# A transformer layer on 8 cores: normalising by scalar_tensor_tensor, four copies moved to another queue, and a new order of steps

### What is the reference?

```python
def _layernorm(x, axis=-1, eps=1e-05):
    m = jnp.mean(x, axis=axis, keepdims=True)
    v = jnp.var(x, axis=axis, keepdims=True)
    return (x - m) / jnp.sqrt(v + eps)

# x (4, 1024, 256), 16 heads of 128, all float32
def attn(x, W_K, W_Q, W_V, W_O):
    k = jnp.einsum('ihd,bpd->biph', W_K, x)
    q = jnp.einsum('ihd,bpd->biph', W_Q, x)
    v = jnp.einsum('ihd,bpd->biph', W_V, x)
    scores = jnp.einsum('biph,biqh->biqp', k, q)
    mask = jnp.tril(jnp.ones((pos, pos), dtype=x.dtype))
    masked = scores * mask - 1e10 * (1.0 - mask)
    attn = jax.nn.softmax(masked / jnp.sqrt(128.0), axis=-1)
    z = jnp.einsum('biqp,biph->biqh', attn, v)
    z_flat = jnp.transpose(z, (0, 2, 1, 3)).reshape(b, pos, -1)
    return jnp.einsum('df,bqf->bqd', W_O, z_flat)

def ffn(x, w1, w2, w3):      # bitlinear(x, w) = x @ quantize(w).T, quantize gives -1, 0 or 1
    return bitlinear(jax.nn.sigmoid(bitlinear(x, w1)) * bitlinear(x, w2), w3)

x = x + attn(_layernorm(x), ...)
x = x + ffn(_layernorm(x), ...)
```

### What does the change do?

Normalising becomes a scalar_tensor_tensor with rstd broadcast, in place of a tensor_scalar with two scalars. Head 0's last V step stands between its score tiles 1 and 2 on TensorE. Of head 1's sixteen copies GpSimd issues four and SyncE twelve (before, eight and eight). In each head both output projection steps stand one QK step later. At the end head 14's last half is evicted and projected before head 15's. Some other steps change places with a neighbour.

```diff
@@
-POOL_FROM, POOL_HEADS = 2, 2
+POOL_FROM = (2, 3)
+POOL_HEADS = len(POOL_FROM)
 PE_BEFORE = [
-    ("V", 0, 2), ("QK", 0, 1), ("QK", 0, 2), ("S", 0, 0), ("S", 0, 1), ("S", 0, 2), ("S", 0, 3), ("V", 0, 3), ("QK", 1, 0),
+    ("V", 0, 2), ("QK", 0, 1), ("QK", 0, 2), ("S", 0, 0), ("S", 0, 1), ("V", 0, 3), ("S", 0, 2), ("S", 0, 3), ("QK", 1, 0),
...
-    ("QK", 2, 0), ("QK", 2, 1), ("QK", 2, 2), ("V", 1, 3),
+    ("QK", 2, 0), ("QK", 2, 1), ("V", 1, 3), ("QK", 2, 2),
 PE_HEAD = [
-    ("QK", 1, 0), ("O", -2, 0), ("QK", 1, 1), ("O", -2, 1), ("QK", 1, 2), ("V", 0, 1),
+    ("QK", 1, 0), ("QK", 1, 1), ("O", -2, 0), ("QK", 1, 2), ("O", -2, 1), ("V", 0, 1),
 PE_AFTER = [
-    ("AV", 15, 4), ("AV", 15, 5), ("L", 4, 0), ("O", 15, 1), ("O", 14, 1), ("UP", 0, 0), ("UP", 0, 1), ("UP", 0, 2),
+    ("AV", 15, 4), ("AV", 15, 5), ("L", 4, 0), ("O", 14, 1), ("O", 15, 1), ("UP", 0, 0), ("UP", 0, 1), ("UP", 0, 2),
 ACT_BEFORE = [
-    ("V", 0, 2), ("QK", 0, 1), ("QK", 0, 2), ("S", 0, 0), ("S", 0, 1), ("W", 0, 2), ("S", 0, 2), ("W", 0, 3), ("V", 0, 3),
+    ("V", 0, 2), ("QK", 0, 1), ("QK", 0, 2), ("S", 0, 0), ("W", 0, 2), ("S", 0, 1), ("S", 0, 2), ("W", 0, 3), ("V", 0, 3),
...
-    ("QK", 2, 2), ("PH", 0, 2), ("V", 1, 3), ("PH", 0, 3), ("W", 1, 5),
+    ("V", 1, 3), ("QK", 2, 2), ("PH", 0, 2), ("PH", 0, 3), ("W", 1, 5),
 ACT_AFTER = [
-    ("T", 15, 5), ("SIG", 0, 0), ("AE", 15, 1), ("L", 4, 0), ("AE", 14, 1), ("UP", 0, 0), ("UP", 0, 1), ("UP", 0, 2),
-    ("HI", 0, 0), ("HI", 0, 1), ("UP", 0, 3), ("UP", 0, 4), ("HI", 0, 2), ("UP", 0, 5), ("HI", 0, 3), ("HI", 0, 4), ("L", 5, 0),
+    ("T", 15, 5), ("SIG", 0, 0), ("AE", 14, 1), ("AE", 15, 1), ("L", 4, 0), ("UP", 0, 0), ("UP", 0, 1), ("HI", 0, 0),
+    ("UP", 0, 2), ("HI", 0, 1), ("UP", 0, 3), ("UP", 0, 4), ("HI", 0, 2), ("UP", 0, 5), ("HI", 0, 3), ("HI", 0, 4), ("L", 5, 0),
 DVE_BEFORE = [
-    ("QK", 0, 2), ("S", 0, 1), ("TR", 0, 0), ("TR", 0, 1), ("S", 0, 2), ("S", 0, 3), ("TR", 0, 2), ("V", 0, 3), ("TR", 0, 3),
+    ("QK", 0, 2), ("S", 0, 1), ("TR", 0, 0), ("S", 0, 2), ("TR", 0, 1), ("S", 0, 3), ("TR", 0, 2), ("V", 0, 3), ("TR", 0, 3),
...
 DVE_HEAD = [
-    ("AE", -2, 0), ("V", 0, 0), ("R", 0, 0), ("QK", 1, 0), ("O", -2, 0), ("QK", 1, 1), ("O", -2, 1), ("QK", 1, 2),
+    ("AE", -2, 0), ("V", 0, 0), ("R", 0, 0), ("QK", 1, 0), ("QK", 1, 1), ("O", -2, 0), ("QK", 1, 2), ("O", -2, 1),
 DVE_AFTER = [
-    ("T", 15, 3), ("T", 15, 4), ("O", 14, 0), ("N", 4, 0), ("T", 15, 5), ("NA", 4, 0), ("AE", 15, 1), ("L", 4, 0),
-    ("AE", 14, 1), ("O", 15, 1), ("O", 14, 1), ("N", 5, 0), ("UP", 0, 0), ("UP", 0, 1), ("UP", 0, 2), ("NA", 5, 0),
+    ("T", 15, 3), ("T", 15, 4), ("O", 14, 0), ("N", 4, 0), ("T", 15, 5), ("NA", 4, 0), ("AE", 14, 1), ("AE", 15, 1),
+    ("L", 4, 0), ("O", 14, 1), ("O", 15, 1), ("UP", 0, 0), ("N", 5, 0), ("UP", 0, 1), ("HI", 0, 0), ("UP", 0, 2), ("HI", 0, 1),
+    ("NA", 5, 0), ("UP", 0, 3), ("UP", 0, 4), ("HI", 0, 2), ("HI", 0, 3), ("HI", 0, 4), ("L", 5, 0), ("UP", 0, 5), ("UP", 1, 0),
...
@@ def moves_at(n, b):
-            return 16 * NB * (NB * n - (NB - POOL_FROM if b < POOL_HEADS else 0))
+            return 16 * NB * (NB * n - (NB - POOL_FROM[b] if b < POOL_HEADS else 0))
@@ SyncE, GpSimd
-                for a in range(POOL_FROM if t < POOL_HEADS else NB):
+                for a in range(POOL_FROM[t] if t < POOL_HEADS else NB):
...
-                    for a in range(POOL_FROM, NB):
+                    for a in range(POOL_FROM[t], NB):
@@ VectorE
                     for b in range(LB):
-                        ve.tensor_scalar(normed[:, ln_blocks(h)[b], :], x[:, b0 + b, :], mean_var[:, at[b], 0:1], rstd[:, at[b]:at[b] + 1],
-                                         ALU.subtract, ALU.mult).then_inc(ln_normed[h], 1)
+                        ve.scalar_tensor_tensor(out=normed[:, ln_blocks(h)[b], :], in0=x[:, b0 + b, :], scalar=mean_var[:, at[b], 0:1],
+                                                in1=rstd[:, at[b]:at[b] + 1].to_broadcast([P, D]), op0=ALU.subtract,
+                                                op1=ALU.mult).then_inc(ln_normed[h], 1)
```

More of the change, by code:

```diff
@@ L420, in move @@
             eng.dma_start(turned[t % 2][c * BLK:(c + 1) * BLK, a * ROW:(a + 1) * ROW],
-                          probs[t % 2][a * BLK:(a + 1) * BLK, c * ROW:(c + 1) * ROW]).then_inc(moved_by_pool[t] if t < POOL_HEADS and a >= POOL_FROM else moved[t % 2], 16)
+                          probs[t % 2][a * BLK:(a + 1) * BLK, c * ROW:(c + 1) * ROW]).then_inc(moved_by_pool[t] if t < POOL_HEADS and a >= POOL_FROM[t] else moved[t % 2], 16)
         @block.sync
@@ L614, in _ @@
                         if h - 2 < POOL_HEADS:
-                            act.wait_ge(moved_by_pool[h - 2], 16 * NB * (NB - POOL_FROM))
+                            act.wait_ge(moved_by_pool[h - 2], 16 * NB * (NB - POOL_FROM[h - 2]))
                     act.wait_ge(s_max, s_at(h, i) + 1)
@@ L629, in _ @@
                         if h < POOL_HEADS:
-                            act.wait_ge(moved_by_pool[h], 16 * NB * (NB - POOL_FROM))
+                            act.wait_ge(moved_by_pool[h], 16 * NB * (NB - POOL_FROM[h]))
                         if h > 0:
```

### What does the profiler show before the change?

One profiled execution on the slowest core, in us unless ns is written; L12 is line 12 of the kernel. 1 busy time (PEld: TensorE's weight loads), 2 busy tenths in 40 slices (PEclk: granted clock), 3 DMA queues, 4 the chain that ended last, 5 costly groups with the idle time before them and its releaser, 6 DMA issues.

```text
span 292.8 us, 5274 instructions; the slowest of 8 cores (291.6 to 292.8 us)
## 1 busy us (share of the span) xinstructions
PE 282.7 (97%) x1776; PEld 255.1 (87%) x1776; DVE 218.5 (75%) x445; ACT 187.6 (64%) x363; POOL 187.6 (64%) x159
## 2 busy tenths in 40 slices
PE   7798999999999999999999999999999999899995
PEld 7777988788989998998989898999999989798994
DVE  4958688787786878686877777777868786576874
ACT  2357587868677666766767667667675657664452
POOL 3603849692909789796969697969697817281100
PEclk9999999999999999999999999999999999999999
DMA  6851655586745444546545354765252414200002
GB/s 147 252 149 37 163 126 149 126 236 151 213 116 127 112 105 131 132 118 188 135 129 127 99 123 129 178 157 125 72 134 71 113 47 113 67 2 1 2 0 72
DMA packets 19594, 34.23 MB, mean 117 GB/s; under 512 B 4592, under 2 KB 6640, under 8 KB 19568
## 3 DMA queue, kind: packets, MB, share of 16 engines
q1 hardware_dynamic: 19056, 32.59, 43.5%
q0 software_dynamic: 512, 1.31, 1.7%
HBM read 13.70 MB, written 0.52 MB: 49 GB/s over the span
## 4 chain that ended last, share of the span: by engine, by line
PE 86%; DVE 4%; POOL 4%; issue 3%; ACT 2%; DMA 1%; ACTq 0%; DVEq 0%; POOLq 0%
PE pj L791 44%; PE scores L791 17%; PE z_bank L905 16%; PE scores L937 4%; PE pj L947 2%; POOL probsT_lo L542 2%; PE scores L873 1%; PE z_bank L890 1%; POOL arena L420 1%; DMA arena<-xk 1%; DVE scores L725 1%; PE pj L858 1%; DVE arena L706 1%; ACT probs L623 1%; DVE stats L695 0%
## 5 line engine op out<-in xcount | busy, mean ns | idle before, releaser
L542 POOL TENSOR_TENSOR probsT_lo<-arena,probsT_hi 128x1024 fp32r<-128x1024 f32 (+3 forms) x60 | 92.2, 1566 | 54.0 <-ACT probsT_hi L634 54.0
L623 ACT ACTIVATE probs<-scores,neg_max 128x256 f32<-128x256 f32 (+3 forms) x60 | 47.7, 795 | 29.1 <-DVE neg_max L725 29.1
L725 DVE CUSTOM_DVE_ANT_0 scores<-scores,hidden_keys 128x256 f32<-128x256 f32 (+1 forms) x64 | 52.6, 825 | 14.0 <-PE scores L791 13.9
L734 DVE STREAM_TRANSPOSE probs<-probs 128x256 f32<-128x256 f32 (+3 forms) x60 | 50.6, 843 | 14.2 <-ACT probs L623 14.1
L634 ACT ACTIVATE probsT_hi<-arena 128x1024 fp32r<-128x1024 f32 (+3 forms) x60 | 42.3, 733 | 0.0
L791 PE MATMUL pj<-xT_hi,w_qk_hi 128*128 128x512 f32 x96 | 38.4, 400 | 0.5 <-POOL w_qk_lo L506 0.5
L791 PE MATMUL pj<-xT_lo,w_qk_hi 128*128 128x512 f32 x96 | 37.8, 394 | 0.0
L791 PE MATMUL pj<-xT_hi,w_qk_lo 128*128 128x512 f32 x96 | 37.4, 390 | 0.0
L791 PE MATMUL pj<-w_v_hi,xT_hi 128*128 128x256 f32 x128 | 36.3, 283 | 0.4 <-DVE xT_lo L676 0.3
L791 PE MATMUL pj<-w_v_hi,xT_lo 128*128 128x256 f32 x128 | 36.2, 283 | 0.0
L791 PE MATMUL pj<-w_v_lo,xT_hi 128*128 128x256 f32 x128 | 36.1, 282 | 0.0
(11 more groups left out here) (112 smaller groups left out, 696.9 us busy)
## 6 DMA issues: line engine op xcount, KB each, us to landing
arena<-probs SPq DMA_DIRECT2D x224, 80.0 KB, 2.1
raw_qkv<-wqkv SPq DMA_DIRECT2D x24, 256.0 KB, 3.8
raw_ff<-w SPq DMA_DIRECT2D x3, 704.0 KB, 6.8
raw_o<-wo SPq DMA_DIRECT2D x8, 256.0 KB, 3.3
raw_ff<-w SPq DMA_DIRECT2D x2, 640.0 KB, 6.2
arena<-probs POOLq DMA_DIRECT2D x16, 80.0 KB, 2.8
arena<-xk SPq DMA_DIRECT2D x4, 256.0 KB, 4.4
stream<-xq SPq DMA_DIRECT2D x1, 512.0 KB, 5.4
```

Source lines behind the costliest of these rows:

```text
L542: gp.tensor_tensor(turned_probs("lo", r), cells_of(turned[h % 2], r), turned_probs("hi", r).bitcast(f32), ALU.subtract).then_inc(pl_done, 1)
L623: sc.activation(cells_of(probs[h % 2][:, :], i), by_cell(src), ACT.Exp, bias=neg_max[:, h, i:i + 1], scale=-1.0, accum_out=row).then_inc(s ...
L725: ve.tensor_tensor_reduce(out=tile, in0=tile, in1=hidden_keys[:, S - keys_of(i):], scale=1.0, scalar=LARGEST, op0=ALU.add, op1=ALU.min, ac ...
L734: ve.transpose(own, own).then_inc(tr_done, 1)
```

### What were the times without the change?

| | before |
|---|---|
| time, median of 3 runs (lowest to highest) | 294.84 us (294.81 to 294.91) |
| the profiled execution's own time, its span | 294.59 us, 292.8 us |
| spans of the 8 cores | 291.6 to 292.8 us |
| TensorE busy (share of the span) | 282.7 us (97%) |
| VectorE busy | 218.5 us (75%) |
| ScalarE busy | 187.6 us (64%) |
| GpSimd busy | 187.6 us (64%) |
| granted TensorE clock, mean of a core | 0.998 to 1.000 |

### What was predicted before the run?

The prediction took TensorE to bound the kernel, with savings only where it waits at the two ends. Its terms of 0.5, 0.6, 0.5 and 0.9 us sum to 2.5 us: 294.84 becomes 292.3 us, between 291.2 and 294.3.

### Did it help?

Change in run time: -0.55%.

| | before | after |
|---|---|---|
| time, median of 8 runs each (lowest to highest) | 294.82 us (294.58 to 295.10) | 292.89 us (292.77 to 294.43) |
| the profiled execution's own time, its span | 294.59 us, 292.8 us | 292.90 us, 291.1 us |
| spans of the 8 cores | 291.6 to 292.8 us | 289.4 to 291.1 us |

The ratio is 0.9945, with a 95% interval of 0.9931 to 0.9959. The medians differ by 1.93 us (0.65%): faster, and inside the predicted range. Executions in which a whole die ran at a lower clock (three of the kernel before, taken beside the experiments, 311 to 328 us) are left out of every ratio.

The account below looks back on a forecast made before the run.

Parts of the forecast that it names:

- Its frame: Middle heads: TensorE is busy all 15.56 us of a head, so time can come only from its waits at the ends.
- The normalising as scalar_tensor_tensor: Start, VectorE's second pair of tiles: about 0.9 us instead of 1.76; about 0.9 us comes free, 0.5 us counted.
- V of head 0 between its score tiles: Head 0's scores: the V step fills TensorE's wait for the exponentials (0.7 us the longest of 0.9), saving 0.6 us.
- Four copies fewer on GpSimd: Near the start: GpSimd's weight split comes 2 us earlier and TensorE's 0.5 us wait for it goes, saving 0.5 us.
- Head 14's half first at the end: End: evicting and projecting head 14's half first hides the other's eviction, removing the wait for z_lo, saving 0.9 us.
- The way in which it might have become slower: Every head: later output projection makes TensorE wait 0.4 us in 12 full heads, 4.8 us, giving 297.1; chance of slower 0.05.

### Why was the prediction right, and wrong in its first step?

The prediction was 292.3 us; the time fell from 294.82 to 292.89 us, in the direction and in the range given, 0.6 us less far. That is about the 0.5 us of its first term, which gave nothing. Its frame held: TensorE is busy all through the middle heads (15.54 us of 15.54), and the change acts where TensorE waited, at the two ends. Its four terms fared differently. Below, "put back alone" means the changed kernel with that one part as it was before.

**The normalising as scalar_tensor_tensor: predicted 0.5 us, worth nothing, and rather a cost.** This is the step that failed. VectorE's second pair of tiles was slow (1.76 us) because GpSimd's subtraction of two SBUF tensors ran beside it; the prediction saw that subtraction in the rows and still counted on the other operation to take the time away. The new operation is held up just as well. On the slowest core the pair took 1.90 us, with GpSimd's 1.31 us subtraction begun 0.29 us after it, and 0.88 us on a core where GpSimd began when the pair was nearly over. With tensor_scalar put back alone the kernel took 292.49 us, no more than with the change (0.4 us less by the medians, with intervals that overlap), and still had tiles of 1.34 us. With the new operation kept and GpSimd's subtraction held back until the pair was done, no tile took more than 0.49 us on any core, and the kernel took 292.33 us. So the cause of the hold-up is the overlap, and which of these two operations meets it does not matter. The prediction took its price, 0.48 us a tile, from the same operation in the output sum. That one reads one of its two large inputs from PSUM and not both from SBUF, and beside GpSimd it is not held up: in the kernel before, all 64 of them took 0.47 to 0.48 us, also where GpSimd was busy all the while:

```profile
103.35 6.14 POOL L542 TENSOR_TENSOR probsT_lo<-arena,probsT_hi 128x1024 fp32r<-128x1024 f32 x4 [2.69 <-ACT probsT_hi L634]
...
104.96 0.87 DVE L754 SCALAR_TENSOR_TENSOR stream<-pj,row_rec,stream 128x256 f32<-128x256 f32 x2
```

The Trainium skill has a rule for this (SBUF — State Buffer, section "Who interferes with whom"): a VectorE instruction with two SBUF inputs contends with a GpSimd instruction that reads SBUF, and so does one in a two-port mode, and the later one is blocked for the whole of the other. By that rule a second tile that begins after GpSimd waits for it to end. On the slowest core the subtraction ends at 9.29 us and the pair at 9.59, which agrees, but for the 0.18 us by which the 0.30 us left is shorter than a whole tile of 0.48. The other order agrees too: on the cores where GpSimd's subtraction began while the second tile was running, the tile kept its 0.48 us and the subtraction took up to 1.58 us in place of 1.27. So who begins first decides who pays. Whether the tensor_scalar ran in a two-port mode no run here shows: at 0.41 us a tile it was hardly shorter than the 0.48 us of the other.

**V of head 0 between its score tiles: predicted 0.6 us, measured 0.61 at first and 0.46 net.** From head 0's first score matmul to head 1's TensorE took 11.42 us in place of 11.92, and a further 0.11 us came in the next stretch; the same lists cost 0.15 us one head later (with them put back, the stretch from head 2 to head 3 takes 13.37 us and not 13.52). With these lists put back alone the kernel took 293.32 us, 0.43 us more than with the change.

**Four copies fewer on GpSimd: predicted 0.5 us, measured 0.60 in its stretch (0.75 without the 0.15 just named), but by two parts of the change together.** This step had the wait right and its worth wrong: by themselves the copies only move the wait. That the number came near is partly luck. With them moved and the old order within a head, TensorE no longer waits for the split weights but 0.86 us for the lo part of z, which stands behind a 1.25 us transpose on VectorE, and the stretch from head 2 to head 3 takes 14.27 us (the kernel before: 14.12, or 14.27 with the 0.15 us that the lists of the start cost there). So the copies alone are worth about nothing, by this estimate. With the new order and the old copies TensorE reaches the weights sooner, waits 1.1 us for them, and the stretch takes 14.50. With both it takes 13.52. Together, the two parts gain 0.63 us by the stretches (0.75, less 0.32 in head 4's stretch, plus 0.2 over the full heads). Each put back alone takes all of that away or more: by the stretches 0.79 us for the copies and 0.63 for the order, by the medians 0.94 and 1.01 (293.83 and 293.90 us). The prediction priced the one wait that the profile showed, and not the one hidden behind it. It took the new order within a head for its greatest danger; in fact this term came only with it.

**Head 14's half first at the end: predicted 0.9 us, measured 1.20, of which 0.34 is given back.** The stretch from head 15's first score matmul to the first feed-forward matmul fell from 24.83 to 23.63 us: both waits for z's lo part went, and the profile counts them as 0.9 us from the modelled ends of the matmuls ahead, while the next matmuls start before such an end where nothing waits: from the start of the layer norm's transposes to the first feed-forward matmul it was 3.24 us (268.63 to 271.87) and is 2.04 (267.81 to 269.85). The stretch behind it grew from 17.60 to 17.94 us. It is 17.61 with the end's lists put back, so the new order brings all of that; in the new order, tensor_scalar in place of the longer operation takes 0.15 of it away (17.79 us). The traces point to the same hold-up as at the start, in the other direction. In the new order two of VectorE's subtractions with both inputs in SBUF run beside GpSimd's rstd for the second block of the layer norm, whose two instructions take 1.50 us and not 0.94. TensorE's transposes of that block began 6.09 us after the first feed-forward matmul and not 5.76, 0.15 us after their tiles were ready; before, the tiles had been ready 1.2 us ahead. So, by this estimate, without the 0.56 us the loss would be gone; this was not tried by itself. With the end's lists put back alone the kernel took 293.84 us, 0.95 us more (0.88 by the stretches): this is the largest part of the measured gain.

**The way in which it might have become slower**, a wait in each head by the ring of three banks (4.8 us in all), did not come. One such wait came, once, of 0.27 us, where the small matmul for the quantising limits takes a place in the ring in head 4's stretch: that stretch grew from 16.24 to 16.56 us and is 16.24 again with the old order. The full heads became 0.02 us shorter.

The main cause of the outcome is the order at the end, head 14's half before head 15's: of about 1.95 us by stages it gives 0.86 (1.20 less 0.34). The copies and the order within a head together give 0.63, and V between the score tiles 0.46. The new operation gives nothing: on the slowest core TensorE's first V matmul was 0.31 us later, 0.14 of it by the longer pair and 0.17 because x came later in that execution.

### What carries over to other kernels?

When two engines slow each other, look at what the other engine's instruction is and when it begins, and move that, before changing one's own operation: here a wait put in front of GpSimd's instruction took the hold-up away on all 8 cores, and the other instruction on VectorE on none. And when a price for an instruction is taken from another place in the kernel, look whether its inputs lie in the same memory there. A wait taken away is worth only as much as the next input of the same step allows; list when all of them come ready before pricing it. Two edits that each look small or harmful alone can be one improvement, so each has to be judged in the order of steps that it will run in.

### What did the runs show of the hardware?

- VectorE's scalar_tensor_tensor with one scalar broadcast along the row takes 0.48 us for 128x256 float32 tiles in SBUF, tensor_scalar with two scalars 0.41 us. Either takes 1.34 to 1.49 us when a 1.3 us GpSimd subtraction of two SBUF tensors is under way. A scalar_tensor_tensor with one of its two large inputs in PSUM keeps its 0.48 us beside GpSimd (in the kernel before none of 64 took more than 0.484 us, and many ran while GpSimd did).
- It goes the other way too. Where GpSimd's subtraction began while VectorE's tile was running, it took up to 1.58 us in place of 1.27 and the tile 0.48. At the end of the kernel GpSimd's add of 128x2 elements took 0.52 us and its power 0.98 us, while VectorE subtracted one SBUF tensor from another (0.41 us from 273.22, 0.42 from 273.89); before, and with the end's lists put back, they took 0.23 and 0.71 us. The start on core 1 of the kernel with the old order within a head, the end after, and the end before:

```profile
7.33 0.88 DVE L707 SCALAR_TENSOR_TENSOR arena<-arena,mean_var,rstd 128x256 f32<-128x256 f32 x2 [0.21 <-POOL rstd L537]
7.76 1.58 POOL L507 TENSOR_TENSOR w_v_lo<-raw_qkv,w_v_hi 128x512 fp32r<-128x512 f32 x1 [0.47 <-ACT w_v_hi L594]
```

```profile
273.20 0.52 POOL L535 TENSOR_SCALAR var_eps<-mean_var 128x2 f32<-128x2 f32 x1 [6.73 <-DVE mean_var L700]
273.22 0.41 DVE L677 TENSOR_TENSOR probsT_lo<-probs,probsT_hi 128x256 fp32r<-128x256 f32 x1
...
273.89 0.42 DVE L677 TENSOR_TENSOR probsT_lo<-probs,probsT_hi 128x256 fp32r<-128x256 f32 x1
273.90 0.98 POOL L537 TENSOR_TENSOR rstd<-var_eps,minus_half 128x2 f32<-128x2 f32 x1 [0.18 <-POOL var_eps L535]
```

```profile
274.43 0.23 POOL L534 TENSOR_SCALAR var_eps<-mean_var 128x2 f32<-128x2 f32 x1 [7.15 <-DVE mean_var L699]
274.84 0.71 POOL L536 TENSOR_TENSOR rstd<-var_eps,minus_half 128x2 f32<-128x2 f32 x1 [0.18 <-POOL var_eps L534]
```

- A stall of 1.4 us at the start can be followed by as much again at a lower TensorE clock. On one core of the run with the old order within a head the granted clock fell to 0.50 (1.2 GHz) after TensorE had waited 1.03 and 1.43 us for normalised tiles, and that core finished 1.4 us after the next. A core with a mean clock of 0.995 or less stands in 14 of 45 executions of the five kernels that have the new normalising and do not hold GpSimd back, in none of 5 with tensor_scalar and the rest of the change, in none of 4 with GpSimd held back (too few to say that it never does), and in 2 of the 33 of the kernel before that ran beside them. The changed kernel's two highest times (293.86 and 294.43 us) are two of the 14. That the longer tiles make the difference between the first count and the last is likely and was not tried by itself.
